# A recommendation tower on one core: the last MLP's dense products in PSUM banks and memory of their own, and another order at the end

## The chip, the cores and the metric

The kernel runs on one core of a Trainium2 chip. The core has TensorE (PE in the rows; PEld is its weight load), VectorE (DVE), ScalarE (ACT), GpSimd (POOL) and SyncE (SP), which each work through their own queue in order and meet through semaphores. The metric is the device time of one execution in microseconds.

## What is computed

For each of 2048 rows, 26 embedding vectors of 128 numbers are looked up in 26 tables; with the dense vector they make 27 features. The 351 inner products of two different features, with the dense vector ahead of them and once more behind, go through a three-layer MLP:

```python
combined = jnp.concatenate([dense_output[:, None, :], embeddings], axis=1)   # (2048, 27, 128)
interactions = jnp.einsum('bfd,bgd->bfg', combined, combined)
z = jnp.concatenate([dense_output, interactions[:, iu, ju]], axis=1)         # 351 pairs
h = jnp.concatenate([z, r_dense_output], axis=1)
h = jnp.maximum(h @ W_top1 + b_top1, 0.0)                                    # 607 -> 512
h = jnp.maximum(h @ W_top2 + b_top2, 0.0)                                    # 512 -> 256
y = h @ W_top3                                                               # 256 -> 1
```

## The kernel before

The batch is cut into 8 chunks of 256 rows, a chunk into two tiles of 128. Chunk 7, tiles 14 and 15, is the last. A list, `plan`, holds the order of all work, and each engine walks through it and issues its own share; the lines 189 to 194 write the end of it.

Per tile, GpSimd gathers the rows of 17 features and SyncE loads the dense vectors, in five groups; TensorE transposes them (`turn`, L480, into the two banks of `ps_turn`) and ScalarE copies them into `x` (L587, one line for all its copies). The other features come from small tables by products with a one-hot matrix (`hot`, L508, into `ps_hot`). Then TensorE makes the inner products of each tile (`gram`, L527): four banks' worth, in turn into the two banks of `ps_gram`, and ScalarE copies each to `cells`. The third bank's worth waits for the copy of the first, the fourth for that of the second. SyncE stores `cells` of a tile to a scratch in HBM when all four are copied (L377), and when both tiles of a chunk are stored it reads the 351 pairs back in another arrangement into `pairs`, with 15 transfers, five for each of three slices of 117 pairs (L388).

The MLP works on slices: `KD` is the dense vector (128 rows), 0 to 2 are the pairs. Layer one needs each input and each weight as a high and a low part; ScalarE rounds the high part (`x_hi`), VectorE subtracts the low one (`x_lo`), and each of the four outputs m of 128 takes three multiplies a slice (L556). Layer two (L562) and layer three (L566) are plain float32, two passes each in the trace for one product. ScalarE takes the sums out of PSUM (`hidden` L679, L681; `y` L587).

For chunks 0 to 6 the pairs are split in one piece (`split_high` on ScalarE, 117 x 768, and `split_low` on VectorE), for the last chunk slice by slice (`last_split`). The MLP of a chunk runs one chunk late, so at the end two follow each other: that of chunk 6, then that of chunk 7. Behind the gram of tile 15 stand, in this order, the split of chunk 6's pairs, its three layers, the four splits of chunk 7 (dense first), its first layer slice by slice, and its other two layers. In the last chunk's first layer `ps_ids` and `ps_mlp` hold m = 0 and 1, the two banks of `ps_turn` m = 2 and 3. The dense parts of chunk 7 go to `x_hi` and `x_lo`, whose slice `KD` chunk 6's layer one reads until it ends.

Of the kernel before, what the change touches and what calls it, by code (L numbers as in the profile page):

```python
# [5 lines left out]
F32 = mybir.dt.float32  # L6
# [58 lines left out]
def build(nc, dense, ids, ids_t, tables, W1, b1, W2, b2, W3, scratch, out):  # L65
# [124 lines left out]
    plan += spread(turns(2 * c)[:-1], hot_items(c, -LATE_STEPS)) + turns(2 * c)[-1:] + grams(2 * c)  # L190
    plan += turns(2 * c + 1) + grams(2 * c + 1)
    plan += [("split_high", c - 1), ("split_low", c - 1)] + mlp(c - 1, 1) + mlp(c - 1, 2) + mlp(c - 1, 3)
    plan += [("last_split", k) for k in slices]
    plan += [("mlp", c, 1, m, k) for k in slices for m in range(M1)] + mlp(c, 2) + mlp(c, 3)

# [21 lines left out]
    with ExitStack() as ctx:  # L217
# [38 lines left out]
        h1, h2 = hidden[:, 0:M1, :], hidden[:, M1:M1 + M2, :]  # L256
        y = sb("y", [1, CHUNK], F32)


# [85 lines left out]
        def mlp_bank(c, layer, m):  # L345

            if c == CHUNKS - 1 and layer == 1 and m >= 2:
                return ps_turn[m % 2][:].rearrange("p f b -> p (f b)")[:, 0:CHUNK]

            if c >= CHUNKS - 2 and (MLP_GROUPS * c + group_index(layer, m)) % 2:  # L350
                return ps_ids[:, 0, :]
            return ps_mlp[:, 0:CHUNK]
# [5 lines left out]

        def dense_to(to, tl):
            return to[:, KD, tl * P:(tl + 1) * P].rearrange("d (s i) -> d s i", s=4)  # L360

# [108 lines left out]
        def _(pe):  # L470
# [60 lines left out]
            def mlp_product(c, layer, m, k):  # L531
# [4 lines left out]
                if k == (KD if layer == 1 else 0) and n >= 1:  # L536

                    if last_chunk and layer == 1:
                        if m < 2:
                            pe.wait_ge(mlp_out, MLP_GROUPS * c)  # L540
                        else:
                            pe.wait_ge(turn_out, turns_to(NT))
# [4 lines left out]
                if layer == 1:  # L547
# [6 lines left out]
                    r = slice_rows(k)  # L554
                    for part, (w, of) in enumerate(((w1_hi, x_hi), (w1_hi, x_lo), (w1_lo, x_hi))):
                        last = nc.tensor.matmul(ps, w[0:r, k, m * P:(m + 1) * P], of[0:r, k, :],  # L556
                                                start=k == KD and part == 0, stop=k == KP - 1 and part == 2)
# [27 lines left out]
        def _(act):  # L585
# [71 lines left out]
            def split_dense(c):  # L657
                if c:
                    act.wait_ge(mlp_ready, MLP_GROUPS * (c - 1) + M1)
                for tl in range(TILES):  # L660
                    last = copy(dense_to(x_hi, tl), dense_of(TILES * c + tl))
                last.then_inc(dense_hi_ready, 1)

            def split_slice(k):
                c = CHUNKS - 1
                if k == KD:
                    split_dense(c)
                    return
                else:
                    act.wait_ge(last_up[k], 16 * per_slice)  # L670
                    last = copy(x_hi[0:KR, k, :], pairs[0:KR, k, :])
                last.then_inc(x_hi_ready, 1)

# [52 lines left out]
        def _(dve):  # L726
# [30 lines left out]
            def split_dense(c):  # L757
                dve.wait_ge(dense_hi_ready, c + 1)
                for tl in range(TILES):
                    last = nc.vector.tensor_tensor(dense_to(x_lo, tl), dense_of(TILES * c + tl),  # L760
                                                   dense_to(x_hi[:].bitcast(F32), tl), ALU.subtract)
                last.then_inc(dense_ready, 1)
# [6 lines left out]
            def split_slice(k):  # L769
                c = CHUNKS - 1  # L770
                if k == KD:
                    split_dense(c)
                    return
                dve.wait_ge(x_hi_ready, c + 1 + k)
                nc.vector.tensor_tensor(x_lo[0:KR, k, :], pairs[0:KR, k, :],
# [61 lines left out]
```

## Time and profile before

| | us |
|---|---|
| median of 3 timed runs | 395.67 (395.3 to 395.87) |
| the profiled execution | 393.96 |
| its span, from the first instruction to the last | 392.1 |
| TensorE busy, matmuls | 350.5 (89% of the span) |
| GpSimd busy | 268.4 (68%) |
| VectorE busy | 236.5 (60%) |
| ScalarE busy | 186.8 (48%) |
| mean granted clock of TensorE | 0.982 |

The profile follows one execution. A chain of waits is the work that ended last, followed back from the end: each piece was released by the one before it. A row of a timeline joins instructions of one kind that stand next to each other; its second number reaches from the first one's start to the last one's end, for queue SPq to the last issue's end. The granted clock is 1.00 at TensorE's upper level (2.4 GHz) and 0.50 at the lower (1.2 GHz). Passes of a multiply overlap in the trace, so work on TensorE is told from start to start.

### The profile page before, as it was taken

Reading aid. Unit: us, or ns where it says so; the run is one execution under the profiler, and the core shown is the slowest. Engines: PE = TensorE matmul, PEld = TensorE weight load, DVE = VectorE, ACT = ScalarE, POOL = GpSimd, SP = SyncE. Lnnn points to the kernel's source line nnn. Section 1 sums busy time; section 2 is a strip of 40 time slices with the busy share of each in tenths; the row PEclk is TensorE's granted clock in tenths of the full one; section 3 lists DMA queues with packets and bytes.
Section 4 is the critical chain, followed back from the end, with each engine's and each line's share of the span. In section 5 each row is a group of like instructions: output and inputs, shape, how many; then the busy total and the mean of one; then the engine's idle time right before and its main releaser. Section 6 shows DMA issues by size and latency. Waiting matters only on the chain.

```text
span 392.1 us, 10149 instructions
## 1 busy us (share of the span) xinstructions
PE 350.5 (89%) x4130; PEld 322.3 (82%) x4130; DVE 236.5 (60%) x697; ACT 186.8 (48%) x343; POOL 268.4 (68%) x284
## 2 busy tenths in 40 slices
PE   0588896988999899989999899989999899988877
PEld 0477886988989799889988799889998799887765
DVE  2589699758845596448845596448845596420010
ACT  4545454354435553465435553465435553365333
POOL 6777777777777777777777777777777777770000
PEclk9998998999999999999999999999999999998989
DMA  8992264144113431144113431144112431143200
GB/s 188 248 228 73 64 206 107 54 114 117 54 48 93 105 98 47 55 110 128 50 55 91 105 96 49 54 112 127 48 55 89 106 98 49 55 106 78 66 12 0
DMA packets 43446, 35.66 MB, mean 91 GB/s; under 512 B 32820, under 2 KB 35524, under 8 KB 43400
## 3 DMA queue, kind: packets, MB, share of 16 engines
q1 hardware_dynamic: 34408, 16.76, 17.9%
q0 software_dynamic: 8832, 18.11, 16.2%
q8 instruction: 33, 0.54, 0.6%
q10 hardware_dynamic: 160, 0.14, 0.2%
q14 instruction: 13, 0.11, 0.1%
HBM read 29.00 MB, written 5.98 MB: 89 GB/s over the span
## 4 chain that ended last, share of the span: by engine, by line
PE 68%; POOL 18%; issue 6%; ACT 6%; DMA 1%; DVE 1%; ACTq 0%; POOLq 0%
PE ps_hot L508 26%; POOL rows L465 18%; PE ps_gram L527 12%; PE ps_mlp L556 10%; PE ps_mlp L562 7%; PE ps_turn L480 6%; ACT x L587 3%; PE ps_mlp L566 2%; PE ps_ids L493 2%; PE ps_ids L556 1%; ACT hidden L679 1%; PE ps_ids L562 1%; PE ps_turn L556 1%; DMA rows<-in_tbl,idx 1%; ACT hidden L681 1%
## 5 line engine op out<-in xcount | busy, mean ns | idle before, releaser
L465 POOL DMA_INDIRECT rows<-in_tbl,idx x276 | 267.5, 969 | 84.9 <-issue 81.4
L744 DVE TENSOR_SCALAR_CACHE_REDUCE onehot<-ids_b,row_no 125x512 fp32r<-125x512 f32 (+1 forms) x326 | 209.4, 690 | 77.7 <-PE ps_hot L508 72.4
L508 PE MATMUL ps_hot<-onehot,tab_hi 125*128 125x256 f32 x588 | 168.6, 315 | 18.6 <-DVE onehot L744 18.6
L508 PE MATMUL ps_hot<-onehot,tab_lo 125*128 125x256 f32 x588 | 152.7, 287 | 0.0
L508 PEld LDWEIGHTS ps_hot<-onehot,tab_hi 125*128 125x128 f32 x588 | 114.9, 195 | 28.2 <-DVE onehot L744 10.0
L508 PEld LDWEIGHTS ps_hot<-onehot,tab_lo 125*128 125x128 f32 x588 | 115.6, 197 | 0.3
L587 ACT ACTIVATE x<-ps_turn 128x512 f32<-128x512 f32 (+1 forms) x82 | 54.9, 674 | 32.8 <-PE ps_turn L480 32.0
L527 PE MATMUL ps_gram<-x 128*54 128x54 f32 x2048 | 60.8, 218 | 10.1 <-ACT x L587 8.9
L527 PEld LDWEIGHTS ps_gram<-x 128*54 128x54 f32 x2048 | 56.3, 133 | 15.7 <-ACT x L587 10.8
L587 ACT ACTIVATE cells<-ps_gram 118x432 f32<-118x432 f32 x64 | 34.0, 531 | 46.3 <-PE ps_gram L527 40.6
L480 PE MATMUL ps_turn<-ident,rows 128*128 128x128 f32 x292 | 46.2, 277 | 2.7 <-DMA rows<-in_tbl,idx 1.3
L587 ACT ACTIVATE x<-ps_hot 128x256 f32<-128x256 f32 (+2 forms) x54 | 33.1, 664 | 11.3 <-PE ps_hot L508 10.5
L480 PEld LDWEIGHTS ps_turn<-ident,rows 128*128 128x128 f32 x292 | 34.4, 142 | 3.8 <-DMA rows<-in_tbl,idx 2.2
L679 ACT ACTIVATE hidden<-ps_mlp,bias 128x256 f32<-128x256 f32 x27 | 12.8, 474 | 50.9 <-PE ps_mlp L556 50.9
L556 PE MATMUL ps_mlp<-x_hi,w_hi 128*128 128x256 f32 (+1 forms) x108 | 31.7, 294 | 2.4 <-DVE x_lo L766 1.8
L556 PE MATMUL ps_mlp<-x_hi,w_lo 128*128 128x256 f32 (+1 forms) x108 | 30.6, 283 | 0.0
L556 PE MATMUL ps_mlp<-x_lo,w_hi 128*128 128x256 f32 (+1 forms) x108 | 30.6, 283 | 0.0
L760 DVE TENSOR_TENSOR x_lo<-x,x_hi 128x128 fp32r<-128x128 f32 x16 | 5.6, 392 | 38.0 <-ACT x_hi L587 38.0
L562 PE MATMUL ps_mlp<-hidden,w 128*128 128x256 f32 x112 | 27.1, 384 | 0.5
L744 DVE DVE_READ_ACCUMULATOR onehot<-ids_b,row_no 125x1 f32 x326 | 26.9, 82 | 0.0
L556 PEld LDWEIGHTS ps_mlp<-x_hi,w_hi 128*128 128x128 f32 (+1 forms) x108 | 20.6, 191 | 3.9 <-DVE x_lo L766 2.0
L562 PEld LDWEIGHTS ps_mlp<-hidden,w 128*128 128x128 f32 x112 | 20.3, 190 | 4.0 <-ACT hidden L681 1.8
(61 smaller groups left out, 207.6 us busy)
## 6 DMA issues: line engine op xcount, KB each, us to landing
gram_scratch<-cells SPq DMA_DIRECT2D x64, 91.1 KB
rows<-in_tbl,idx POOLq DMA_INDIRECT x276, 2.5
pairs<-gram_scratch SPq DMA_DIRECT2D x96, 26.0 KB
x<-in_tbl SPq DMA_DIRECT2D x3, 448.0 KB
rows<-in_r_dense_output SPq DMA_DIRECT2D x16, 64.0 KB
w<-in_tbl SPq DMA_DIRECT2D x2, 448.0 KB
hidden<-in_W_top SPq DMA_DIRECT2D x3, 234.0 KB
cells<-in_tbl SPq DMA_DIRECT2D x1, 560.0 KB
```

Of the source, the lines that this page charges most:

```text
L465: pool.indirect_dma_start(rows[:, t % 2, row_slot[f], :], None, tables[f - 1], bass.IndirectOffsetOnAxis(ap=idx[:, t, f - 1:f], axis=0)).t ...
L480: last = nc.tensor.transpose(ps_turn[n % 2][:, j, :], rows[:, t % 2, row_slot[f], :], ident[:])
L493: last = nc.tensor.matmul(ps_ids[:, j, :], pick[0:r, at:at + 1].to_broadcast([r, P]), of[:], start=True, stop=True)
L508: last = nc.tensor.matmul(ps_hot[unit % 2][:, j, :], tab[0:VP, s, :], onehot[0:VP, n % OH_BUFS, j, :], start=(s == 0 and part == 0 and j = ...
L527: last = nc.tensor.matmul(ps_gram[n % 2][half * HALF:half * HALF + TWO, i * TWO:(i + 1) * TWO], two, two, start=True, stop=True)
L556: last = nc.tensor.matmul(ps, w[0:r, k, m * P:(m + 1) * P], of[0:r, k, :], start=k == KD and part == 0, stop=k == KP - 1 and part == 2)
L562: last = nc.tensor.matmul(ps, w2[:, k, m * P:(m + 1) * P], h1[:, k, :], start=k == 0, stop=k == M1 - 1)
L566: last = nc.tensor.matmul(ps[0:1, :], w3[:, k:k + 1], h2[:, k, :], start=k == 0, stop=k == M2 - 1)
L587: return nc.scalar.activation(to, of, ACT.Copy)
L679: last = nc.scalar.activation(h1[:, m, :], ps, ACT.Relu, bias=bias1[:, m:m + 1])
L744: nc.vector.tensor_scalar(onehot[0:VP, n % OH_BUFS, 0:many, :], ids_b[0:VP, unit % IDS_BUFS, 0:many, :], row_no[UNIT_STEPS[u]][0:VP, s:s + ...
L760: last = nc.vector.tensor_tensor(dense_to(x_lo, tl), dense_of(TILES * c + tl), dense_to(x_hi[:].bitcast(F32), tl), ALU.subtract)
```

## The change

It moves work of the end and gives it other places in memory. The dense split of chunk 7 stands between the second and third group of turns of tile 15 and writes to the memory of the high and low part of table 20 (`tab_hi`, `tab_lo`), behind the last lookup that reads them. The dense products of chunk 7 with m = 0 and 1 stand ahead of tile 15's gram, those with m = 2 and 3 behind it; m = 0 and 1 use the banks of `ps_hot`. The split of chunk 6's pairs stands behind the first bank of that gram. The slices of chunk 7 follow one by one with their products, and layer three of chunk 6 stands behind the products of slice 0. A copy of a slice waits for the end of chunk 6's layer one.

On TensorE, ahead of the gram of tile 15. Before: the last transposes and the gram's first banks (`ps_turn0`, `ps_turn1`: the two banks of the turns).

```order
L480 MATMUL ps_turn0<-ident,rows 128x128 x4
L480 MATMUL ps_turn1<-ident,rows 128x128 x4
L480 MATMUL ps_turn0<-ident,rows 128x128 x4
L480 MATMUL ps_turn1<-ident,rows 128x128 x2
L527 MATMUL ps_gram0<-x 54x54 x16
L527 MATMUL ps_gram1<-x 54x54 x16
```

After: six multiplies with the dense parts, now in table 20's memory, stand between.

```order
L488 MATMUL ps_turn1<-ident,rows 128x128 x2
L567 MATMUL ps_hot0<-tab_hi20,w1_hi 128x256
L567 MATMUL ps_hot0<-tab_lo20,w1_hi 128x256
L567 MATMUL ps_hot0<-tab_hi20,w1_lo 128x256
L567 MATMUL ps_hot1<-tab_hi20,w1_hi 128x256
L567 MATMUL ps_hot1<-tab_lo20,w1_hi 128x256
L567 MATMUL ps_hot1<-tab_hi20,w1_lo 128x256
L535 MATMUL ps_gram0<-x 54x54 x16
L535 MATMUL ps_gram1<-x 54x54 x16
```

The six stood behind layer three of chunk 6; six more of them, into `ps_turn`, now follow the gram's last bank.

On ScalarE, the copies of tile 15. Before: turns, cells, and then the split of chunk 6's pairs (`x_hi<-pairs`, 117 x 768).

```order
L587 ACTIVATE x<-ps_turn 128x128x4 x2
L587 ACTIVATE x<-ps_turn 128x128x2x2
L587 ACTIVATE x<-ps_turn 128x128x4
L587 ACTIVATE x<-ps_turn 128x128x2
L587 ACTIVATE cells<-ps_gram 118x54x8 x4
L587 ACTIVATE x_hi<-pairs 117x768
```

After:

```order
L598 ACTIVATE x<-ps_turn 128x128x4 x2
L598 ACTIVATE tab_hi<-x 128x128 x2
L598 ACTIVATE x<-ps_turn 128x128x2x2
L598 ACTIVATE x<-ps_turn 128x128x4
L598 ACTIVATE x<-ps_turn 128x128x2
L598 ACTIVATE cells<-ps_gram 118x54x8
L598 ACTIVATE x_hi<-pairs 117x768
L598 ACTIVATE cells<-ps_gram 118x54x8 x3
```

The two dense copies (`tab_hi<-x`) came up among the turns, the split of the pairs among the cells.

On ScalarE, from layer two of chunk 6 (`hidden`) to the slices of chunk 7 (`x_hi<-pairs`, 117 x 256). Before:

```order
L681 ACTIVATE hidden<-ps_mlp,bias 128x256
L681 ACTIVATE hidden<-ps_ids,bias 128x256
L587 ACTIVATE y<-ps_mlp 1x2x4x32
L587 ACTIVATE x_hi<-x 128x128 x2
L587 ACTIVATE x_hi<-pairs 117x256 x3
```

After:

```order
L690 ACTIVATE hidden<-ps_mlp,bias 128x256
L690 ACTIVATE hidden<-ps_ids,bias 128x256
L598 ACTIVATE x_hi<-pairs 117x256
L598 ACTIVATE y<-ps_mlp 1x2x4x32
L598 ACTIVATE x_hi<-pairs 117x256 x2
```

The first slice now stands ahead of `y` of chunk 6, the other two behind it, and the dense copies are gone from here.

The diff:

```diff
--- before.py
+++ after.py
@@ -188,10 +188,14 @@
 
     c = CHUNKS - 1
     plan += spread(turns(2 * c)[:-1], hot_items(c, -LATE_STEPS)) + turns(2 * c)[-1:] + grams(2 * c)
-    plan += turns(2 * c + 1) + grams(2 * c + 1)
-    plan += [("split_high", c - 1), ("split_low", c - 1)] + mlp(c - 1, 1) + mlp(c - 1, 2) + mlp(c - 1, 3)
-    plan += [("last_split", k) for k in slices]
-    plan += [("mlp", c, 1, m, k) for k in slices for m in range(M1)] + mlp(c, 2) + mlp(c, 3)
+    plan += turns(2 * c + 1)[:2] + [("dense_split", c)] + turns(2 * c + 1)[2:]
+
+    plan += [("mlp", c, 1, m, KD) for m in range(M1 // 2)]
+    plan += grams(2 * c + 1)[:1] + [("split_high", c - 1), ("split_low", c - 1)] + grams(2 * c + 1)[1:]
+    plan += [("mlp", c, 1, m, KD) for m in range(M1 // 2, M1)] + mlp(c - 1, 1) + mlp(c - 1, 2)
+    for k in range(KP):
+        plan += [("last_split", k)] + [("mlp", c, 1, m, k) for m in range(M1)] + (mlp(c - 1, 3) if k == 0 else [])
+    plan += mlp(c, 2) + mlp(c, 3)
 
 
     shown_at = {}
@@ -255,6 +259,9 @@
         hidden = sb("hidden", [P, M1 + M2, CHUNK], F32)
         h1, h2 = hidden[:, 0:M1, :], hidden[:, M1:M1 + M2, :]
         y = sb("y", [1, CHUNK], F32)
+
+        last_dense_hi, last_dense_lo = (t[UNITS[0][0]][:].rearrange("p c d -> p (c d)")[:, 0:CHUNK]
+                                        for t in (tab_hi, tab_lo))
 
 
         half_cells = [cells[0:VP, n, :, :].rearrange("p c i -> p (c i)") for n in range(2)]
@@ -344,8 +351,8 @@
 
         def mlp_bank(c, layer, m):
 
-            if c == CHUNKS - 1 and layer == 1 and m >= 2:
-                return ps_turn[m % 2][:].rearrange("p f b -> p (f b)")[:, 0:CHUNK]
+            if c == CHUNKS - 1 and layer == 1:
+                return ps_hot[m][:, 0, :] if m < 2 else ps_turn[m % 2][:].rearrange("p f b -> p (f b)")[:, 0:CHUNK]
 
             if c >= CHUNKS - 2 and (MLP_GROUPS * c + group_index(layer, m)) % 2:
                 return ps_ids[:, 0, :]
@@ -356,8 +363,9 @@
         def dense_of(t):
             return x[:, slot(t), :, 0].rearrange("d (i s) -> d s i", s=4)
 
-        def dense_to(to, tl):
-            return to[:, KD, tl * P:(tl + 1) * P].rearrange("d (s i) -> d s i", s=4)
+        def dense_to(c, to, last_to, tl):
+            to = to[:, KD, :] if c < CHUNKS - 1 else last_to
+            return to[:, tl * P:(tl + 1) * P].rearrange("d (s i) -> d s i", s=4)
 
         def cells_of(c):
             return scratch[c].rearrange("a b i -> (a b i)")[0:BLOCKS * CELLS * FOURS]
@@ -537,7 +545,7 @@
 
                     if last_chunk and layer == 1:
                         if m < 2:
-                            pe.wait_ge(mlp_out, MLP_GROUPS * c)
+                            pe.wait_ge(look_out, units_to(CHUNKS))
                         else:
                             pe.wait_ge(turn_out, turns_to(NT))
                     elif n <= MLP_GROUPS * (CHUNKS - 2):
@@ -552,8 +560,11 @@
                     elif m == 0 and (k == 0 or last_chunk):
                         pe.wait_ge(x_ready, c + 1 + k)
                     r = slice_rows(k)
-                    for part, (w, of) in enumerate(((w1_hi, x_hi), (w1_hi, x_lo), (w1_lo, x_hi))):
-                        last = nc.tensor.matmul(ps, w[0:r, k, m * P:(m + 1) * P], of[0:r, k, :],
+                    hi, lo = x_hi[0:r, k, :], x_lo[0:r, k, :]
+                    if last_chunk and k == KD:
+                        hi, lo = last_dense_hi, last_dense_lo
+                    for part, (w, of) in enumerate(((w1_hi, hi), (w1_hi, lo), (w1_lo, hi))):
+                        last = nc.tensor.matmul(ps, w[0:r, k, m * P:(m + 1) * P], of,
                                                 start=k == KD and part == 0, stop=k == KP - 1 and part == 2)
                 elif layer == 2:
                     if c == 0 and m == 0 and k == 0:
@@ -655,21 +666,19 @@
                 copy(x_hi[0:KR, 0:KP, :], pairs[0:KR, :, :]).then_inc(x_hi_ready, 1)
 
             def split_dense(c):
-                if c:
+                if c == CHUNKS - 1:
+                    act.wait_ge(hot_used, len(hot_steps))
+                    act.wait_ge(turn_out, turns_to(NT - 1, 1))
+                elif c:
                     act.wait_ge(mlp_ready, MLP_GROUPS * (c - 1) + M1)
                 for tl in range(TILES):
-                    last = copy(dense_to(x_hi, tl), dense_of(TILES * c + tl))
+                    last = copy(dense_to(c, x_hi, last_dense_hi, tl), dense_of(TILES * c + tl))
                 last.then_inc(dense_hi_ready, 1)
 
             def split_slice(k):
-                c = CHUNKS - 1
-                if k == KD:
-                    split_dense(c)
-                    return
-                else:
-                    act.wait_ge(last_up[k], 16 * per_slice)
-                    last = copy(x_hi[0:KR, k, :], pairs[0:KR, k, :])
-                last.then_inc(x_hi_ready, 1)
+                act.wait_ge(mlp_ready, MLP_GROUPS * (CHUNKS - 2) + M1)
+                act.wait_ge(last_up[k], 16 * per_slice)
+                copy(x_hi[0:KR, k, :], pairs[0:KR, k, :]).then_inc(x_hi_ready, 1)
 
             def take_mlp(c, layer, m):
                 n = MLP_GROUPS * c + group_index(layer, m)
@@ -757,8 +766,8 @@
             def split_dense(c):
                 dve.wait_ge(dense_hi_ready, c + 1)
                 for tl in range(TILES):
-                    last = nc.vector.tensor_tensor(dense_to(x_lo, tl), dense_of(TILES * c + tl),
-                                                   dense_to(x_hi[:].bitcast(F32), tl), ALU.subtract)
+                    last = nc.vector.tensor_tensor(dense_to(c, x_lo, last_dense_lo, tl), dense_of(TILES * c + tl),
+                                                   dense_to(c, x_hi, last_dense_hi, tl).bitcast(F32), ALU.subtract)
                 last.then_inc(dense_ready, 1)
 
             def split_input(c):
@@ -767,11 +776,7 @@
                                         x_hi[0:KR, 0:KP, :].bitcast(F32), ALU.subtract).then_inc(x_ready, 1)
 
             def split_slice(k):
-                c = CHUNKS - 1
-                if k == KD:
-                    split_dense(c)
-                    return
-                dve.wait_ge(x_hi_ready, c + 1 + k)
+                dve.wait_ge(x_hi_ready, CHUNKS + k)
                 nc.vector.tensor_tensor(x_lo[0:KR, k, :], pairs[0:KR, k, :],
                                         x_hi[0:KR, k, :].bitcast(F32), ALU.subtract).then_inc(x_ready, 1)
```

## Rows read from the trace of the kernel before

**Rows 1.** The chain of waits over the end, in order: start us, length us, what.

```profile
357.70 5.01 PE ps_gram L527 x128
...
363.17 0.84 ACT x_hi L587
...
364.03 0.97 DVE x_lo L766
...
365.05 1.34 PE ps_mlp L556 x9
366.39 1.44 PE ps_ids L556 x12
...
375.36 0.61 ACT y L587
...
376.51 0.69 DVE x_lo L760 x2
...
377.34 0.59 PE ps_ids L556 x3
...
385.03 1.99 PE ps_ids L562 x8
```

**Rows 2.** ScalarE's timeline: start, us, line, out<-in, count [idle before <-releaser].

```profile
350.99 0.53 ACT L587 ACTIVATE cells<-ps_gram 118x432 f32<-118x432 f32 x1 [1.17 <-PE ps_gram L527]
...
354.00 1.20 ACT L587 ACTIVATE x<-ps_turn 128x512 f32<-128x512 f32 x2
355.77 1.88 ACT L587 ACTIVATE x<-ps_turn 128x512 f32<-128x512 f32 x3 [0.57 <-PE ps_turn L480]
...
360.89 0.53 ACT L587 ACTIVATE cells<-ps_gram 118x432 f32<-118x432 f32 x1 [0.90 <-PE ps_gram L527]
...
362.74 0.53 ACT L587 ACTIVATE cells<-ps_gram 118x432 f32<-118x432 f32 x1 [0.27 <-PE ps_gram L527]
...
374.20 0.47 ACT L681 ACTIVATE hidden<-ps_ids,bias 128x256 f32<-128x256 f32 x1 [1.25 <-PE ps_ids L562]
...
375.77 0.71 ACT L587 ACTIVATE x_hi<-x 128x128 fp32r<-128x128 f32 x2
```

**Rows 3.** Windows: us, busy us (instructions) of PE, PEld, DVE, ACT, POOL; PEclk; DMA share, GB/s.

```profile
349.87:353.31 3.44, 3.44 (x128) 3.36 (x129) 0.00 (x0) 1.59 (x3) 2.52 (x4) 1.00 0.45 90
353.31:357.70 4.39, 2.60 (x22) 1.92 (x18) 0.00 (x0) 3.55 (x6) 0.73 (x1) 1.00 0.51 100
357.70:362.62 4.92, 4.92 (x128) 4.86 (x128) 0.00 (x0) 1.59 (x3) 0.00 (x0) 0.65 0.19 61
...
374.90:378.30 3.40, 1.38 (x10) 0.99 (x9) 1.68 (x5) 2.05 (x6) 0.00 (x0) 1.00 0.00 0
378.30:381.70 3.40, 3.40 (x18) 3.40 (x18) 0.00 (x0) 0.00 (x0) 0.00 (x0) 0.50 0.00 0
```

**Rows 4.** TensorE's timeline over the end, the same columns as in rows 2.

```profile
356.60 0.41 PE L480 MATMUL ps_turn<-ident,rows 128*128 128x128 f32 x2 [0.42 <-ACT x L587]
...
370.54 1.89 PE L562 MATMUL ps_mlp<-hidden,w 128*128 128x256 f32 x8
372.27 1.89 PE L562 MATMUL ps_ids<-hidden,w 128*128 128x256 f32 x8
...
383.21 0.28 PE L556 MATMUL ps_ids<-x_hi,w_hi 117*128 117x256 f32 x1
```

**Rows 5.** By tile: instructions that touch pairs, from 340 us on: ns min/median/max, starts.

```profile
L587 ACT ACTIVATE x_hi<-pairs x4: 399/400/834, 363.2 to 377.0; 117x256 fp32r<-117x256 f32 x3, 117x768 fp32r<-117x768 f32 x1
L775 DVE TENSOR_TENSOR x_lo<-pairs,x_hi x3: 416/416/416, 377.1 to 377.8; 117x256 fp32r<-117x256 f32 x3
```

**Rows 6.** SyncE's queue over the end, where it issues transfers.

```profile
348.60 7.79 SPq L388 DMA_DIRECT2D pairs<-gram_scratch  x15
356.44 8.22 SPq L377 DMA_DIRECT2D gram_scratch<-cells  x8
366.92 6.45 SPq L388 DMA_DIRECT2D pairs<-gram_scratch  x15
```

## The prediction

> **What bounds the kernel now.** I read the chain of waits in order of time first, then ScalarE's and TensorE's timelines along it, the granted clock by stretches, and last SyncE's queue. All that the change moves stands at the end, within some three microseconds of the start of tile 15's gram at 357.70 or behind it, so only that end was read closely. From 357.70 to the second layer of the last MLP at 385.03 [rows 1] lie 27.33 us; from 385.03 to the end of the span (392.1) another 7.0, which the change doesn't touch.
>
> In these 27.33 us TensorE stands still twice and runs slowly twice. First stand: the gram ends at 362.6, three dense products of chunk 6 follow, and the next multiply comes at 365.05. It waits for x_lo (DVE, 364.03 + 0.97), that for x_hi (ScalarE, 363.17 + 0.84), and that stands on ScalarE behind the last copy of cells (362.74) [rows 1, 2]. Second stand: after layer three of chunk 6 come y on ScalarE (375.36), the dense copies x_hi (375.77) and DVE's x_lo (376.51 + 0.69), one after the other, and the last MLP begins at 377.34 [rows 1, 2]. The slow stretches: the gram of tile 15 has a mean clock of 0.65 and takes 4.92 us, that of tile 14 at 1.00 takes 3.44; and of the last MLP 3.4 us run at 0.50 (1.2 GHz instead of 2.4) [rows 3]. Ahead of the first, TensorE was busy 2.60 of 4.39 us, with little but turns; ahead of the second 1.38 of 3.40 us [rows 3].
>
> Unit prices: a first-layer multiply at full clock is 1.44 / 12 = 0.120 us; a pass of layers two and three (372.27 − 370.54) / 8 = 0.216 [rows 1, 4]. Each product with a slice of W1 is three multiplies, 0.36 us; a slice for all four m is twelve, 1.44 us.
>
> **Part by part.** The same instructions run in both kernels but one wait of ScalarE; the change only moves them.
>
> (a) The dense split of chunk 7 (two ScalarE copies, two DVE subtractions) moves from behind y to between the second and third copy of tile 15's turns. These copies ended at 354.00 + 1.20 = 355.20, and the third began at 355.77 because it waited for its transposes [rows 2]. The two dense copies (0.71 us together [rows 2]) can begin about 355.1, behind the second copy, and end at 355.8. Queued behind them is the third turn copy: I take no delay, with 0.1 as the upper end. The new wait on the hot steps asks for lookups that lie ahead of tile 14's gram (349.87 [rows 3]). DVE is idle there; its subtractions (0.69 [rows 1]) end at 356.5.
>
> (b) Two of the four dense products of chunk 7 (six multiplies, 0.72) go ahead of gram 15. TensorE's last two transposes start at 356.60 [rows 4], the gram starts at 357.70 when the last turn copy is through (355.77 + 1.88 [rows 2]). From 356.9 to 357.6 the six fit in the hole. Cost 0; without that cover the whole 0.72.
>
> (c) The gram. With real products in the hole I expect the clock to stay at 1.00, as for tile 14. There the first cells copy came 1.12 us after the start (350.99, start 349.87), and a bank takes a quarter of 3.44, 0.86 [rows 2, 3]. New is x_hi of chunk 6 between the first and second cells copy. At full clock: first copy 358.82, x_hi 0.43 later (as 362.74 to 363.17 [rows 1, 2]), 359.25 to 360.08, second copy 360.05 to 360.58. The fourth bank of the gram uses the buffer that this copy frees, so TensorE waits for it until 360.6, and the bank ends at 361.5. Thus 3.8 us in place of 4.92: **−1.1**. (Tile 14 took 3.44; the copy in between costs 0.35.) The last cells copy follows at 361.7, as the first did 0.26 behind its bank, and ends at 362.2, not 363.27 (362.74 + 0.53), so stores and reads of the last pairs start 1.1 earlier.
>
> The Trainium skill (TensorE: Matmul & The Clock Gate, Part 4: PE-mode transpose) says that transposes do not engage the full clock as matmuls do. This trace has a half-clock gram right behind a stretch of little but transposes, which agrees; by that rule only the six multiplies would speak for the full clock, and the clock could fall all the same: that is rival 1.
>
> (d) Behind the gram: the other two dense products of chunk 7 (+0.72), then the MLP of chunk 6. Its x_lo is through at 361.1 (0.96 behind x_hi), so nothing waits: 48 multiplies, 5.76 us. From the gram's end to layer two: 0.72 + 5.76 = 6.48, where before it took 370.54 − 362.62 = 7.92 [rows 3, 4]: **−1.4**. Layer two takes 3.45 in both: it ends at 371.4, before at 374.0.
>
> (e) The last stretch. Slice 0's copy now stands on ScalarE right behind the second copy of layer two, ahead of y. The copy of layer two starts 0.2 behind the layer (before 374.20 behind 374.0 [rows 2], now 371.6), the slice's 0.4 later, 0.40 long, then DVE 0.42 [rows 5]: TensorE goes on at 372.9, a wait of 1.5 us. Twelve multiplies to 374.35, layer three (four passes, 0.86) to 375.2. Slices 1 and 2 are queued behind y on ScalarE, and y waits for layer three: y starts 375.45, slice 1 at 375.87 (0.41 behind, as 375.36 to 375.77 [rows 1, 2]), DVE done 376.7, TensorE at 376.75: a second wait of 1.5 us. Then 24 multiplies at full clock; the second layer starts 1.8 us after the third slice begins, as before (383.21 to 385.03 [rows 1, 4]). The third slice begins at 378.2, so that start is at **380.0**. From the end of layer two to there 8.6 us, before 385.03 − 374.0 = 11.0: **−2.4**. Of this 1.5 is the slow clock (3.4 us at half clock [rows 3] hold some sixteen multiplies, eighteen with those at the edges, which take 1.9 at full), 0.9 shorter waits.
>
> Do the reads keep up? A read's landing I bound by SyncE: its last store was issued at 356.44 + 8.22 = 364.66, and the wait on those stores ended when reads began at 366.92 [rows 6]: 2.3 us. Reads then come 0.43 apart (6.45 / 15). With 1.1 off, slices land at about 370.2, 372.4 and 374.5; they are asked for at 372.0, 375.9 and 376.2. Hidden.
>
> Sum: −1.1 −1.4 −2.4, that is −5.0 with the rounding (385.03 to 380.0). The profiled execution took 393.96 us, its span 392.1; that gives 389.0 and 387.1. The timed runs' median lies 1.7 us above the profiled one; I take the gain from it unchanged: 395.67 − 5.0 = **390.7 us**.
>
> **Rivals.**
> 1. *The gram stays at half clock.* Then its banks come as in the old rows: the second cells copy starts at 360.89 anyway [rows 2], x_hi fits in ScalarE's hole ahead of it, the gram ends at 362.6, and only its 1.1 us is lost: 391.8. For it: the turns still fill most of the stretch ahead. Against: 0.72 us of multiplies in it.
> 2. *The last MLP stays at half clock,* since there are now two waits of 1.5 us in it. For: the clock fell behind a stretch with a wait of 2.0. Against: between the two waits TensorE has 2.3 us of work, more than ahead of the old drop. Price 1.5: 392.2; with rival 1 393.3.
> 3. *Late reads in front of the gram's copies (slower).* x_hi of chunk 6 waits for fifteen reads, the last issued at 348.60 + 7.79 = 356.4 [rows 6]; by the 2.3 us they land at 358.7, asked for at 359.25. Behind it on ScalarE now stand three cells copies, and behind these the gram's last two banks, the stores and all that follows. Each us beyond 359.25 is a us at the end. It decides from 5 us on, a landing after 364.3, 7.9 us behind the issue: then 395.7 and more, say 397. Before, the same lateness was covered until 363.17.
> 4. *No gain:* the waits that are left grow by what was saved, since ScalarE's order of slices decides and not TensorE's work: 395.7. The rows speak against it: ScalarE is idle most of this stretch.
> 5. *More gain:* the timed runs lie 1.7 us above the profiled one; if that is one more slow stretch in the end, it goes too: 389.0.
>
> **How the numbers follow.** Forecast 0.62 (390.7, give or take 0.7 for restarts of TensorE behind two waits that I placed to a tenth or two, and up to 0.7 in (b) if the six multiplies aren't covered); rival 1 alone 0.11; rival 2 alone 0.13; both 0.04; rival 3 0.03; rival 4 0.03; rival 5 0.04. The range takes the forecast's spread and rivals 1 and 2, most of rival 5, and leaves out both slow clocks together, 3 and 4: 389.2 to 393.0. A measurement of this kernel can tell about 0.2% (0.8 us) from no change. Faster by more: 0.62 + 0.11 + 0.13 + 0.04 + 0.04 = 0.94, less 0.01 for their edges, 0.93; same 0.03 and a bit, 0.04; slower 0.03.
>
> **What would show it.** (a, b) six multiplies ps_hot<-tab_hi/tab_lo between the last transposes and a gram that starts at 357.7; a later start is the cover gone. (c) a mean clock near 1.00 and under 4 us for gram 15, x_hi 768 wide between two cells copies. (d) no idle time ahead of chunk 6's first layer. (e) two waits of 1.5 us, the first behind DVE's slice 0, the second behind slice 1 with y before it, and no stretch at 0.50 before the end. Wrong it would be if a stand of TensorE over 2 us were left, if a slice were waited for by ScalarE on its reads, or if the clock fell in a new place.

## The result, and the profile after

The changed kernel takes **392.69 us** in the median of 20 runs (391.13 to 394.11); the kernel before, in the same series, 396.12 (392.45 to 397.84). The ratio is **0.9927** with an interval of 0.9908 to 0.9946: faster by some 3 us, where 5.0 were forecast.

| | before | changed |
|---|---|---|
| timed, median us | 396.12 | 392.69 |
| profiled execution, us | 393.96 | 393.94 |
| its span, us | 392.1 | 391.2 |
| start of tile 15's gram, us | 357.70 | 361.52 |
| from there to layer two of chunk 6, us | 12.84 | 10.35 |
| from there to layer two of chunk 7, us | 27.33 | 22.67 |
| from there to the end of the span, us | 34.4 | 29.7 |

The two profiled executions take the same time, yet the end of the changed one is 4.7 us shorter: it reached tile 15's gram 3.8 us later. Executions part early: the chain of waits goes through GpSimd's gathers up to 91.5 us before and 96.3 after, and the gram of tile 3 starts at 119.82 and 123.57. From there to tile 15's gram both need the same, 237.88 and 237.95. In the four profiles of the unchanged kernel below, tile 15's gram starts at 357.70, 360.62, 359.55 and 360.19. So all distances below are counted from the start of that gram.

The chain of waits of the changed kernel over the end, in the columns of [rows 1]:

```profile
360.80 0.71 PE ps_hot L567 x6
...
361.52 1.03 PE ps_gram L535 x32
...
363.06 0.83 ACT x_hi L598
363.90 0.43 ACT cells L598
...
364.37 1.01 PE ps_gram L535 x32
365.38 0.91 PE ps_turn L567 x6
366.29 1.43 PE ps_mlp L567 x12
...
375.90 0.41 ACT x_hi L598
...
376.34 0.44 DVE x_lo L780
...
376.82 0.98 PE ps_hot L567 x6
...
378.52 0.97 PE ps_mlp L577 x4
...
379.51 0.02 ACT y L598
...
379.92 0.42 ACT x_hi L598
...
380.36 0.44 DVE x_lo L780
...
380.84 0.97 PE ps_hot L567 x6
...
384.19 1.99 PE ps_ids L573 x8
```

The first long stand of [rows 1], between the gram and the first layer of chunk 6, is gone: the gram's last bank, six dense products and the MLP of chunk 6 follow one another. The second has become two short ones. A stand is time in which TensorE waits; its timeline gives the length in the brackets, counted from the modelled end of the pass ahead:

```profile
358.85 1.10 PE L488 MATMUL ps_turn<-ident,rows 128*128 128x128 f32 x8 [0.67 <-ACT x L598]
360.39 0.41 PE L488 MATMUL ps_turn<-ident,rows 128*128 128x128 f32 x2 [0.44 <-ACT x L598]
...
361.52 3.86 PE L535 MATMUL ps_gram<-x 128*54 128x54 f32 x128
365.31 0.39 PE L567 MATMUL ps_turn<-tab_hi,w_hi 128*128 128x256 f32 x1
...
371.87 1.89 PE L573 MATMUL ps_mlp<-hidden,w 128*128 128x256 f32 x8
373.60 1.89 PE L573 MATMUL ps_ids<-hidden,w 128*128 128x256 f32 x8
376.82 0.39 PE L567 MATMUL ps_hot<-x_hi,w_hi 117*128 117x256 f32 x1 [1.33 <-DVE x_lo L780]
377.04 0.28 PE L567 MATMUL ps_hot<-x_lo,w_hi 117*128 117x256 f32 x1
...
378.45 1.02 PE L577 MATMUL ps_mlp<-hidden,w 128*1 128x256 f32 x4
380.84 0.38 PE L567 MATMUL ps_hot<-x_hi,w_hi 117*128 117x256 f32 x1 [1.37 <-DVE x_lo L780]
...
384.19 1.99 PE L573 MATMUL ps_ids<-hidden,w 128*128 128x256 f32 x8 [0.22 <-ACT hidden L688]
```

And the windows over the gram, chunk 6's first layer and the last MLP (the columns of [rows 3]; PEclk is the third number from the end; the first ends 0.14 ahead of the gram's next product):

```profile
361.52:365.17 3.65, 3.51 (x128) 3.36 (x128) 0.96 (x1) 2.17 (x4) 0.00 (x0) 1.00 0.27 87
365.17:371.87 6.70, 6.70 (x64) 6.64 (x59) 0.00 (x0) 1.95 (x4) 0.00 (x0) 1.00 0.26 70
376.82:380.84 4.02, 2.65 (x16) 1.74 (x16) 0.48 (x2) 1.12 (x3) 0.00 (x0) 1.00 0.01 1
380.84:384.19 3.35, 3.13 (x25) 2.93 (x25) 0.28 (x1) 1.26 (x4) 0.00 (x0) 1.00 0.00 0
```

All four read 1.00: neither of the two stretches at half clock of [rows 3] is left in the end.

One difference lies outside the span, and no row ahead of the prediction shows it. A run's time less its span is 1.75 to 1.94 us in 53 timed runs of the kernel before, in the three series of the experiments (mean 1.86). In the changed kernel it is 1.91 to 3.45 in 20 runs, mean **2.62**. Of the 4.7 us that the end gains, 0.8 is given back there.

### The profile page after: what moved, and what is told of

Its sections match the earlier page's. It is cut to its first block, busy times and chain, and to the rows that moved or that the text cites. A ratio compares the mean times of both kernels' runs of the same rounds, so it can differ in the third digit from the quotient of the medians.

```text
span 391.2 us, 10153 instructions
## 1 busy us (share of the span) xinstructions
PE 350.6 (90%) x4130; PEld 322.0 (82%) x4130; DVE 236.9 (61%) x697; ACT 186.6 (48%) x343; POOL 269.7 (69%) x284
## 4 chain that ended last, share of the span: by engine, by line
PE 73%; POOL 13%; ACT 6%; issue 5%; DMA 2%; DVE 1%; ACTq 0%
PE ps_hot L516 30%; POOL rows L473 13%; PE ps_gram L535 12%; PE ps_mlp L567 10%; PE ps_mlp L573 7%; PE ps_turn L488 6%; ACT x L598 3%; PE ps_ids L501 2%; PE ps_mlp L577 2%; DMA rows<-in_tbl,idx 2%; ACT hidden L688 1%; PE ps_ids L573 1%; PE ps_hot L567 1%; ACT hidden L690 1%; PE ps_ids L567 1%
## 5 line engine op out<-in xcount | busy, mean ns | idle before, releaser
L516 PE MATMUL ps_hot<-onehot,tab_hi 125*128 125x256 f32 x588 | 170.8, 318 | 16.1 <-DVE onehot L753 16.1
L516 PEld LDWEIGHTS ps_hot<-onehot,tab_lo 125*128 125x128 f32 x588 | 116.8, 199 | 0.3
L535 PE MATMUL ps_gram<-x 128*54 128x54 f32 x2048 | 59.5, 215 | 9.6 <-ACT x L598 8.2
L535 PEld LDWEIGHTS ps_gram<-x 128*54 128x54 f32 x2048 | 54.9, 130 | 15.3 <-ACT x L598 10.1
L567 PE MATMUL ps_mlp<-x_hi,w_hi 128*128 128x256 f32 (+1 forms) x104 | 30.2, 290 | 0.6 <-ACT hidden L688 0.2
L567 PE MATMUL ps_mlp<-x_hi,w_lo 128*128 128x256 f32 (+1 forms) x104 | 29.4, 282 | 0.0
L567 PE MATMUL ps_mlp<-x_lo,w_hi 128*128 128x256 f32 (+1 forms) x104 | 29.3, 282 | 0.0
L598 ACT ACTIVATE ids_b<-ps_ids 125x512 f32<-125x512 f32 (+1 forms) x39 | 21.4, 548 | 4.0 <-PE ps_ids L501 3.4
```

Of the source, the lines that this page charges most:

```text
L516: last = nc.tensor.matmul(ps_hot[unit % 2][:, j, :], tab[0:VP, s, :], onehot[0:VP, n % OH_BUFS, j, :], start=(s == 0 and part == 0 and j = ...
L535: last = nc.tensor.matmul(ps_gram[n % 2][half * HALF:half * HALF + TWO, i * TWO:(i + 1) * TWO], two, two, start=True, stop=True)
L598: return nc.scalar.activation(to, of, ACT.Copy)
```

## The experiments

The way is the distance from the start of tile 15's gram to the last MLP's second layer (27.3 before, 22.7 changed), from one profile of each kernel. Beside it stand the mean span of the timed runs and the mean time around it, which is a run's time less its span.

| kernel | way, us | mean span | around | median us | ratio to before, interval |
|---|---|---|---|---|---|
| before again (b1) | 27.33 | 394.5 | 1.86 | 396.63 | 1.0013 [0.9983, 1.0042] |
| changed | 22.67 | 390.0 | 2.62 | 392.69 | 0.9927 [0.9908, 0.9946] |
| changed again (a1) | 22.67 | 389.9 | 2.70 | 392.65 | 0.9908 [0.9878, 0.9938] |
| b_warm | 25.87 | 392.6 | 1.85 | 394.08 | 0.9968 [0.9936, 0.9999] |
| b_split | 24.13 | 390.8 | 1.84 | 392.83 | 0.9900 [0.9861, 0.9939] |
| a_nolead | 23.38 | 390.9 | 2.44 | 393.05 | 0.9940 [0.9914, 0.9967] |
| a_l3first | 21.30 | 388.5 | 1.82 | 390.42 | 0.9863 [0.9827, 0.9898] |
| a_best | 20.10 | 387.6 | 1.88 | 389.31 | 0.9829 [0.9788, 0.9870] |
| a_shift | 22.75 | 390.0 | 1.82 | 391.57 | 0.9890 [0.9855, 0.9924] |
| a_l3shift | 21.29 | 388.2 | 1.84 | 390.50 | 0.9859 [0.9826, 0.9891] |

The kernel before has a mean span of 393.9 to 394.0 in the three series beside these.

**Both kernels again.** Are the half-clock stretches there in every execution?

> The kernel before once more, unchanged. Yardstick: from the start of tile 15's gram to the start of the last MLP's second layer, 27.33 us in the first trace of this kernel, 22.67 in the changed one (384.19 - 361.52). Theory R (the two half-clock stretches, 1.1 and 1.5 us, are paid in some executions only): 24.7 with neither, 25.8 with the gram's alone, 26.2 with the last MLP's alone, 27.3 with both; most likely 26.2. Theory S (this kernel always pays both, the changed one sometimes pays new ones): 27.3 again. Theory E (what was lost against the forecast was lost ahead of the end): the gram of tile 14 starts at 350 again, against 353.64 in the changed kernel; by R it starts anywhere from 349 to 354. Time by all: as before, 395.9 give or take 1.

> The changed kernel once more, unchanged. R: the yardstick is 22.7 again, give or take 0.1, with no half-clock stretch in the end, and the gram of tile 14 starts anywhere from 349 to 354. S: 23.5 to 24.2 with a half-clock stretch in the last MLP. E: the gram of tile 14 starts at 353.6 again. Time: R and E 0.9915 of the kernel before, S the same on the mean.

In b1 the way has the same 27.33 us, but the slow stretches lie elsewhere:

```profile
360.62:363.92 3.30, 3.30 (x128) 3.28 (x128) 0.00 (x0) 1.59 (x3) 0.00 (x0) 1.00 0.29 96
368.00:371.40 3.40, 3.40 (x18) 3.40 (x17) 0.00 (x0) 0.81 (x2) 0.00 (x0) 0.50 0.23 35
381.70:385.10 3.40, 3.40 (x18) 3.40 (x18) 0.00 (x0) 0.00 (x0) 0.00 (x0) 0.50 0.02 5
```

Here the gram runs at 1.00 and the next product starts 3.44 us behind its start (364.06), as for tile 14; the first slow stretch comes behind it, 1.5 us after the stand of 1.81 us that waits for x_lo. The cost is the same; only the place differs. In the changed kernel both profiles show none. That the stretches come in some executions only, theory R, has nothing for it in these profiles. Nor has theory E: the gram of tile 14 starts at 352.93 in b1 and 353.88 in a1, so a late start comes in the kernel before too.

**The kernel before, unused multiplies in two holes (b_warm).** The helper that issues them is left out here.

```diff
-    plan += turns(2 * c + 1) + grams(2 * c + 1)
-    plan += [("split_high", c - 1), ("split_low", c - 1)] + mlp(c - 1, 1) + mlp(c - 1, 2) + mlp(c - 1, 3)
+    plan += turns(2 * c + 1) + [("warm", 6)] + grams(2 * c + 1)
+    plan += [("split_high", c - 1), ("split_low", c - 1)] + mlp(c - 1, 1) + mlp(c - 1, 2) + mlp(c - 1, 3) + [("warm", 12)]
```

> The kernel before with multiplies added whose result nobody reads: six ahead of the gram of tile 15, twelve behind layer three of chunk 6, where TensorE waits. They take 0.72 and 1.44 us in holes of 0.70 and 2.02. R: no half-clock stretch in the end in any execution, yardstick 24.7 (27.33 - 1.1 - 1.5); on the mean the time falls by what the clock costs on the mean, about 1.2 us (0.997 of the kernel before). S: by 2.6 us (0.9935), as every execution paid both. If the clock isn't the cause of the slow multiplies: yardstick 27.3, time unchanged.

The twelve multiplies fill the second stand (2.02 us, of which 0.44 is left), and its slow stretch is gone: 27.33 becomes 25.87, and 394.08 us. 24.7 was expected with both stretches gone, and that missed: the stand of 1.81 behind the gram stays, and so does a slow stretch behind it, against which the six ahead of the gram do not help. The ratio, 0.9968, is the number of theory R, but one of two stretches removed gives it, not R's reason. The two windows:

```profile
366.50:369.90 3.40, 3.40 (x18) 3.40 (x17) 0.00 (x0) 0.93 (x2) 0.00 (x0) 0.50 0.22 33
376.00:381.00 5.00, 4.52 (x33) 3.68 (x32) 1.69 (x5) 2.29 (x7) 0.00 (x0) 1.00 0.01 3
```

**Only the split of chunk 6 moved (b_split).**

```diff
-    plan += turns(2 * c + 1) + grams(2 * c + 1)
-    plan += [("split_high", c - 1), ("split_low", c - 1)] + mlp(c - 1, 1) + mlp(c - 1, 2) + mlp(c - 1, 3)
+    plan += turns(2 * c + 1)
+    plan += grams(2 * c + 1)[:1] + [("split_high", c - 1), ("split_low", c - 1)] + grams(2 * c + 1)[1:] + mlp(c - 1, 1) + mlp(c - 1, 2) + mlp(c - 1, 3)
```

> The kernel before with one edit: the split of chunk 6 (x_hi on ScalarE, x_lo on VectorE) stands behind the first copy of tile 15's gram, as in the changed kernel; no dense product moves. The measure is the way from the start of tile 15's gram to the last MLP's second layer (27.3 us before, 22.7 changed); its first part, to layer two of chunk 6, is 12.84 before and 10.35 changed. Theory, the wait for x_lo is worth itself and takes the slow clock with it: the gram takes about 3.6 at full clock, three dense and nine slice products times four follow without a hole, 3.6 + 5.8 = 9.4 to 9.7 for the first part, 24.0 to 24.3 in all, the kernel about 3.2 us faster than before (392.7). Rival, the slow stretch comes anyway (it belongs to the turns ahead, and only real products in the hole drive it off): the first part is 11.0 to 11.3, 25.5 to 25.8 in all, the kernel 1.6 us faster (394.3). Time around the span 1.86, as in the kernel before, if that hangs on the order of the last slices; open otherwise.

24.13 us and 392.83: the theory. Moving one copy and one subtraction takes 3.2 of the 4.66 us: the stand of 1.81 and a slow stretch (1.7) at once, less 0.35 for the copy inside the gram. The second slow stretch stays, behind the stand of 2.02 that this kernel keeps. Its gram, which takes 3.79 from its start to the next product at 365.94, and that stretch:

```profile
362.15:365.80 3.65, 3.51 (x128) 3.36 (x128) 0.96 (x1) 2.17 (x4) 0.00 (x0) 1.00 0.29 94
378.90:382.30 3.40, 3.40 (x19) 3.40 (x18) 0.55 (x2) 0.00 (x0) 0.00 (x0) 0.50 0.00 0
```

**No dense product ahead of the gram (a_nolead).**

```diff
-    plan += [("mlp", c, 1, m, KD) for m in range(M1 // 2)]
...
-    plan += [("mlp", c, 1, m, KD) for m in range(M1 // 2, M1)] + mlp(c - 1, 1) + mlp(c - 1, 2)
+    plan += [("mlp", c, 1, m, KD) for m in range(M1)] + mlp(c - 1, 1) + mlp(c - 1, 2)
```

> The changed kernel, but all four dense products of the last MLP stand behind tile 15's gram; none is ahead of it. Theory, the two products ahead lie in a hole and only save their own 0.72 us: 23.4 from the gram's start to the last MLP's second layer (changed 22.7), the kernel 0.7 us slower than the changed one (393.4). Rival, they also keep the clock up in the gram: a stretch at half clock stands in the gram or behind it, 1.3 to 1.7 more, 24.7 to 25.1 in all, 2.0 to 2.4 us slower (394.9).

23.38, the theory to a few hundredths: the two products only save their own 0.71. In this one profile the gram runs at 1.00 with nothing but turns ahead of it:

```profile
360.17:363.82 3.65, 3.51 (x127) 3.36 (x128) 0.96 (x1) 2.17 (x4) 0.00 (x0) 1.00 0.27 88
```

**Layer three ahead of slice 0 (a_l3first), and all slice copies ahead of y too (a_best).** The first:

```diff
-    plan += [("mlp", c, 1, m, KD) for m in range(M1 // 2, M1)] + mlp(c - 1, 1) + mlp(c - 1, 2)
+    plan += [("mlp", c, 1, m, KD) for m in range(M1 // 2, M1)] + mlp(c - 1, 1) + mlp(c - 1, 2) + mlp(c - 1, 3)
     for k in range(KP):
-        plan += [("last_split", k)] + [("mlp", c, 1, m, k) for m in range(M1)] + (mlp(c - 1, 3) if k == 0 else [])
+        plan += [("last_split", k)] + [("mlp", c, 1, m, k) for m in range(M1)]
```

> The changed kernel with layer three of chunk 6 ahead of slice 0 again, as before: y, then the slices, on ScalarE. Theory, two waits of 1.33 and 1.37 us become one of about 1.5 (y 0.42, copy 0.40, subtraction 0.42, and the hops between): 21.4 to 21.7 from the gram's start to the last MLP's second layer (changed 22.7), 1.1 us faster (391.6, if the time around the span stays). Rival, layer three in between keeps the clock up, and behind one longer wait the slow stretch comes back: 22.9 to 23.3, no faster than the changed kernel. On the time around the span (2.6 in the changed kernel, 1.86 before): 2.6 if it hangs on where TensorE's instructions are cut into fetches, since their count is the same; 1.86 if it hangs on the wait ahead of slice 1, which is gone here.

21.30: the two stands become one of 1.37, as the theory said, and the clock stays up without layer three in between.

```diff
-    for k in range(KP):
-        plan += [("last_split", k)] + [("mlp", c, 1, m, k) for m in range(M1)] + (mlp(c - 1, 3) if k == 0 else [])
+    plan += [("last_split", k) for k in range(KP)] + mlp(c - 1, 3)
+    plan += [("mlp", c, 1, m, k) for k in range(KP) for m in range(M1)]
```

> The changed kernel with layer three of chunk 6 ahead of all products of chunk 7's slices, and all three slice copies on ScalarE ahead of y. In the changed kernel TensorE waited 1.33 us for slice 0 and 1.37 for slice 1. Here layer three (0.95 us) fills the first wait, from 376.0 where the second copy of layer two ends, the products begin at about 377.0 and go on without a wait: 36 x 0.12 = 4.3 us, against 6.9 from 376.82 to 383.7. Yardstick 22.67 - 2.5 = 20.2 if slice 2's reads are landed by 379.4; time 0.6% below the changed kernel. Rival: slice 2 lands late (its last read is issued at 376.07), ScalarE stands at it, y and the third slice wait: 20.6 to 21.2.

20.10 and 389.31 us: it beats both kernels. Layer three runs while ScalarE and VectorE split slice 0, and y stands behind all three copies. A stand of 0.17 is left, and the next limit shows on ScalarE: the third slice waits for its read.

```profile
376.32 0.71 ACT L598 ACTIVATE x_hi<-pairs 117x256 fp32r<-117x256 f32 x2
377.82 0.42 ACT L598 ACTIVATE x_hi<-pairs 117x256 fp32r<-117x256 f32 x1 [0.79 <-DMA pairs<-gram_scratch]
```

**Where the 0.8 us around the span come from (a_shift, a_l3shift).** The page's queue rows (packets, MB, share of 16 engines' time) differ in one count. Instructions are fetched in packets of 16 KB; the kernel before has 33 of them inside its span, the changed kernel 32. The two rows, before and changed, and then what the changed kernel's DMA view shows behind the end of the span, 391.2 to 396:

```profile
q8 instruction: 33, 0.54, 0.6%
q8 instruction: 32, 0.52, 0.6%
```

```profile
q8 instruction: 1, 0.02, 1.3%
```

The 33rd comes at 393.2, two us behind the end; in the kernel before it comes at 382.0, ten us ahead of it. If these fetches go along with TensorE's instructions, more of them early should move the last one. So the changed kernel was given 24 small unused multiplies (64 columns) early, where TensorE waits for gathers: nothing of the end moves, but it stands further on in the instructions. (The helper is left out.)

```diff
-        plan += spread(turns(2 * c + 1), with_turns)
+        plan += ([("idle", 24)] if c == 0 else []) + spread(turns(2 * c + 1), with_turns)
```

> The changed kernel with 24 small unused multiplies (64 columns) added early, where TensorE waits for the gathers of tile 1 anyway; nothing of the end is touched, but all of TensorE's later instructions stand 48 places further on. Theory, the 0.8 us that the changed kernel loses outside its span come from the last fetch of TensorE's instructions, which comes 2 us after the end of the span in its traces and 10 us ahead of the end in the others; here a fetch falls some 140 instructions ahead of the end and comes inside the span: time around the span 1.85 to 1.9, span as in the changed kernel (390.0), 391.9 in all, 0.8 us faster than the changed kernel. Rival, the fetch is not the cause, or hangs on the order of the last slices and not on the place: 2.6 around the span, 392.7 in all. The way from the gram's start to the last MLP's second layer stays 22.7 in both.

The fetch comes at 376.8, inside the span (33 on its page). The time around the span falls to 1.82 (1.78 to 1.88 in six runs), the mean span stays at 390.0. So the 0.8 us hang on that fetch. The traces say so too: in the three profiles where it is late (changed, a1, a_nolead) it ends 2.95, 3.30 and 2.89 us behind the span, and their times around the span are 2.71, 3.06 and 2.65, each 0.24 less; in the ten others they are 1.80 to 1.90. In a_nolead, where it was late in the profile too, the time around the span is 1.82 to 1.91 in four of eleven runs and 2.13 to 3.26 in the others: it is not late in every execution. In a_l3first and a_best, with as many instructions as the changed kernel, it comes in time. What decides was tried once more, with a_l3first and 12 such multiplies, which put its stand at the place in the instructions where the changed kernel waits for slice 1:

> The kernel with layer three ahead of slice 0 (a_l3first: 390.42 us, 1.82 around the span, last fetch inside it) with 12 small unused multiplies added early, so that TensorE's instructions of the end stand 24 places further on. What is tested: the last fetch comes late where TensorE stands still just when it has 88 recorded instructions left (the wait for slice 1 in the changed kernel, at 8346 of 8434) and comes in time where it runs through that place. Here the stand is the wait for slice 0, and the shift puts it at 8346 of 8458 recorded. Theory: the fetch comes after the end of the span, 32 packets in the page's instruction queue instead of 33, time around the span 2.4 to 2.7 in the mean with values from 1.8 to 3.4, some 391.2 us in all. Rival, the order of layer three and the slices decides and not the place: 1.82 around the span, 390.4 in all. Either way 21.3 from the gram's start to the last MLP's second layer.

Fetch at 377.0, 1.84 around the span: the rival's number. A stand at that place is not what makes the fetch late. Why it is late in the changed kernel and in a_nolead stays open; that it costs the 0.8 us is shown.

**Two more profiles of the kernel before (b2, b3).** The spans of the timed runs fall by 3.9 to 4.0, not by 4.66. Does the kernel before now and then pay one slow stretch only?

> The kernel before, unchanged, for one more profile. Its spans in the timed runs lie only 3.9 to 4.0 above those of the changed kernel, while the end of its two profiles is 4.66 longer. Theory, both slow stretches in the end come in every execution: 27.3 from the gram's start to the last MLP's second layer, 34.4 to the end of the span. Rival, an execution now and then pays one only: 25.6 and 32.7.

> The kernel before, unchanged, for one more profile, as the one ahead of it: 27.3 and 34.4 us if both slow stretches come in every execution, 25.6 and 32.7 if this one pays one only.

27.31 and 27.34: all four profiles pay two. The granted clock of the timed runs agrees nearly: it is 0.980 in the mean of 54 runs of the kernel before and 0.9876 in 58 runs of those without a slow stretch in the end (changed, a1, a_nolead, a_l3first, a_best, a_shift). Times the spans that is 7.9 and 4.85 us of lost clock, 3.06 apart, where the two stretches, 3.41 us each at half clock, make 3.41.

So some 0.6 us more is lost ahead of the end. If the timed runs' end is as long as the profile's, the mean span less that length puts the start of tile 15's gram at 359.5 to 360.1 in the sets of runs of the kernel before (359.7 over all), at 359.7 in b_warm and b_split, and at 359.9 to 360.5 in the seven sets with the moved dense split. The profiles narrow it down: from the gram of tile 3 to that of tile 15 it takes 237.8 in the mean of the six profiles without the moved dense split and 237.9 in five with it (238.25 and 238.46 in the two with multiplies added early), so at most 0.1 is lost there. The gram of tile 3 itself starts anywhere from 119.8 to 124.4, in a part of the plan that the change does not touch. Whether the rest is lost ahead of it, is chance, or means that the end of some timed runs differs from the profiled ones, stays open.

## Why the prediction was wrong, and where it was right

**The step that failed** is the one that carries the sum to the timed runs: "The timed runs' median lies 1.7 above the profiled one; I take the gain from it unchanged." The end gained 4.66 us in both pairs of profiles, against 5.0; most of the 0.34 that lack are in (e). The timed median gained 3.4 in the series of the result and 3.3 in the next (395.92 to 392.65). The sum held nothing for the time around the span, which rose by 0.76: shown, by the late fetch. Nor did it hold anything for what lies ahead of tile 15's gram, which by the count above is 0.6 longer in the mean, with its cause open: 4.66 − 0.76 − 0.6 = 3.3. By the median that the prediction started from, 395.67, the ratio gives 392.8, at the upper end of its range and near where rivals 1 and 2 were put (391.8 to 393.3); neither of them is the reason.

**(a), (b)** as forecast. The third turn copy starts 1.77 behind the first, before (354.00 to 355.77 [rows 2]) and after (357.78 to 359.55); the gram starts 1.13 behind the last transposes, before 1.10. The six products fit in the hole, and a_nolead prices them at 0.71.

**(c)** The size was right; the reason is not shown. From its start to the six products behind it (365.31) the gram takes 3.79, before 4.92: −1.13 against −1.1. x_hi begins 0.42 behind the start of the first cells copy, as drawn, and costs 0.35 (3.44 in b1, 3.79 here). "With real products in the hole I expect the clock to stay at 1.00": it stayed, but a_nolead and b_split have none there and the same gram at 1.00, and b1, b2 and b3 have it at 1.00 with the turns alone. A slow stretch comes once in this part of the kernel before, in the gram (one profile of four) or behind the stand of 1.81 (three). Where it comes behind the stand, the removal of that stand, which was booked under (d), removes it: b_split shows this in its profile, and its mean span lies 3.1 below that of the kernel before in the same series. In the first profile the clock fell at about 357.84, five us ahead of the stand, which therefore did not cause it there (columns of [rows 3]):

```profile
357.00:358.00 1.00, 0.30 (x9) 0.30 (x10) 0.00 (x0) 0.61 (x1) 0.00 (x0) 0.92 0.67 171
358.00:359.00 1.00, 1.00 (x28) 1.00 (x26) 0.00 (x0) 0.00 (x0) 0.00 (x0) 0.50 0.52 180
```

Whether the six products keep the clock up in such an execution stays open. With turns alone ahead of it the gram is slow in one profile of six (before, b1, b2, b3, b_split, a_nolead), with multiplies there in none of seven (b_warm and all the changed ones but a_nolead); that is too few to tell. Rival 1 did not come. The rule of the Trainium skill (TensorE: Matmul & The Clock Gate, Part 4: PE-mode transpose) that transposes do not engage the full clock, which stood beside it, agrees with the first profile and not with the five others in which turns alone lay ahead.

**(d)** 6.56 from the gram to layer two, where 6.48 was worked out and 7.92 stood: −1.36 against −1.4. Together (c) and (d) give 2.49 of 2.5, 12.84 to 10.35.

**(e)** 12.32 from layer two of chunk 6 to layer two of chunk 7, before 14.49: −2.17 against −2.4. The two waits were right: counted from start to start as the prediction did, the first is 376.82 − 371.87 − 3.45 = 1.50, and from layer three's start to slice 1 it is 2.39, where 2.40 was drawn. What was mis-sized are the multiplies around them. The first behind each stand lies 0.22 ahead of the second (376.82, 377.04) and not 0.12, and slice 0's twelve take 1.63 up to layer three where 1.44 was put; from slice 1 to layer two it is 3.35 instead of 3.25. No slow stretch came: rival 2 falls too.

**Rival 3** (late reads) did not come: x_hi began at 363.06, 0.42 behind the start of the first cells copy, as drawn. **Rival 4** falls with the end's 4.66. **Rival 5** looked at the 1.7 us as a third slow stretch in the end; b1, b2 and b3, whose times (395.7 to 396.8) are those of the timed runs, show two as well, and reach the gram 1.9 to 2.9 later.

What another order would save was not asked: layer three between slice 0 and slice 1 makes two stands where one would do. That is 1.37 us (a_l3first), 2.57 with the copies ahead of y (a_best).

## What to carry to other kernels

Count a gain from a fixed event to the end, in more than one profile: two executions of one kernel start the same last stage three us apart, which hides or fakes a gain of that size. A stand of TensorE costs its own length, and here stands of 1.8 and 2.0 us had a slow stretch behind them in most profiles, which cost another 1.7; look for the engine that holds it (here one copy queued behind four others, 3.2 us) before moving multiplies into holes. And look at a run's time less its span: a saving inside the span can be partly given back outside it.

## What the runs showed of the hardware that was not expected

- A late instruction fetch can lengthen an execution outside its span: 1.82 to 1.88 us around the span in the mean where the profile has the last fetch inside it, 2.4 to 2.7 in the three sets of runs whose profile has it two us behind the end. In these three profiles the time around the span ends a constant 0.24 us short of the fetch's own end. The Trainium skill (Runtime: NRT & Kernel Launch, Instruction fetch mechanics) calls the cost of crossing a 16 KiB boundary mostly hidden; here one such block was not, for 0.8 us, and a few unused instructions ahead hid it again.
- In the end of these kernels half-clock stretches of 3.4 us began behind the stand of 2.02 us in all five profiles that have it, and behind that of 1.81 in four of five (b1, b2, b3, b_warm), while none followed the ten stands of 1.33 to 1.37 in six profiles. In the fifth, the first profile of the kernel before, the stretch lay in the gram, ahead of the stand of 1.81, at the same total: the same instructions in the same order put it there in one execution and behind in three.
- The first multiply of a group lies some 0.2 us ahead of the second, where the others lie 0.12 apart, at a granted clock of 1.00: behind a stand (376.82 to 377.04), and as much where TensorE comes straight from the gram (365.31 to 365.54).
